# Cross-attention scores formed in both orientations, with keys and queries packed through DRAM

## The chip, the core and the metric

The program runs on one core of one Trainium2 chip. The metric is the device time in microseconds of one execution; a span is the time from the first to the last instruction in a profiled execution.

The engines are named as the profile names them: PE is TensorE (PEld its weight loads), DVE VectorE, ACT ScalarE, POOL GpSimd, SP SyncE, whose queue issues DMAs.

## What is computed

The reference is a two-layer decoder block on x of shape 16 x 100 x 256 (16 sequences, 100 rows): self-attention, cross-attention, a mixture of 8 experts, a gated recurrence, a masked cross-attention, a mixture of 16 experts, each followed by a residual sum and a layer norm. The change touches the two cross-attentions only. The second of them, in the reference's words:

```python
query = _split_heads(q @ wq + bq)
key = _split_heads(k @ wk + bk)
value = _split_heads(v @ wv + bv)
scale = 1.0 / np.sqrt(D_K).astype(np.float32)
scores = jnp.einsum('bhqd,bhkd->bhqk', query, key) * scale
scores = jnp.where(mask == 0, -jnp.inf, scores)
attn = jax.nn.softmax(scores, axis=-1)
out = jnp.einsum('bhqk,bhkd->bhqd', attn, value)
```

There are 16 heads of 16 dimensions, and each sequence attends to 361 keys of a context. The first cross-attention is the same without the mask.

## The kernel before

The stages run one after another, with a barrier of all engines between them. `cross_attention` is called twice: xa0 (no mask) and xa1 (with mask). Each call handles 16 sequences in a software pipeline; every engine runs its own instruction list in order, and semaphore waits (`need`) tie them together. One step of the pipeline has eight places p = 0 to 7, one for each pair of heads.

For one sequence the kernel does this:

- PE projects q with four-pass float32 products (L774: eight products on 100 columns). The weights are laid out so that each of four tiles of 128 rows holds four heads twice. DVE adds the bias (L927), ACT rounds to float32r (L886), POOL takes the remainder (L707) and masks both parts per head (L712, eight instructions).
- PE projects keys and values (L787, L797) as three float32r products for each operand pair (high by high, high by low, low by high). ACT and DVE write the keys' high part and remainder into the two halves of the rows of `kr` (L872, L970).
- For a pair of heads, `pair_scores` forms scores of 100 rows x 362 keys in two PSUM banks: two float32r products for each head (L747, L748), and in xa1 one bf16 product ahead of them that adds -1e30 where the mask is zero (L746). DVE takes the maximum of each row over the 361 keys (L977), ACT takes exp(score - maximum) into `pr` (L881), and `pair_transposes` turns the result with six PE transposes (L758) into `ps_t`. DVE and ACT copy the halves to `pT` (L917, L855), keys on partitions, which is what the product with the values needs (L813, 48 small products, where a column of ones yields the sum).
- L819, L824 and L829 turn, scale and project the output; DVE and POOL normalise it (L946 to L961, L699).

PSUM is full: four banks for scores (`ps_s`), two for turned probabilities (`ps_t`), one for projections (`ps_p`), one for outputs (`ps_o`). In the profile the prefixes xa0_ and xa1_ are both shown as xa_.

## Time and profile before

| | us |
|---|---|
| time before, median of 3 runs | 1834.34 (1829.51 to 1839.12) |
| span of the profiled execution | 1833.3 |
| PE busy in it | 1496.5 (82%) |
| DVE busy | 1049.2 (57%) |
| ACT busy | 804.2 (44%) |
| POOL busy | 864.7 (47%) |
| xa0, first instruction to last normalised tile | 359.8 |
| xa1, the same | 391.9 |

The span is the profiled execution's own measure, and stands 1.0 us under the median of the three runs. The first six lines come from the page and the times, the last two from a view of stretches. PE's busy time counts the whole life of each product, overlapped with the next, so the start of one product to the start of the next is what a product costs in a dense run.

### The profile page before, as it was taken

How to read it: one execution, taken by the hardware profiler on the slowest of the kernel's cores; microseconds unless marked ns; L12 is line 12 of the kernel's file. 1: busy time of each engine (PE TensorE's matmuls, PEld its weight loads, DVE VectorE, ACT ScalarE, POOL GpSimd, SP SyncE). 2: the span in 40 equal slices, each digit the busy share in tenths (PEclk: the TensorE clock that was granted, in tenths of full speed). 3: DMA queues.
4: the chain of work that ended last, by engine and by line, in shares of the span. 5: the costliest groups of instructions: out<-in, count | busy, mean ns of one | idle time of the engine just before them, and what ended most of it. 6: DMA issues, size and time to landing. Idle time of an engine off the chain costs nothing. (4 is left out here: it accounts for less than half of the span.)

```text
span 1833.3 us, 38957 instructions
## 1 busy us (share of the span) xinstructions
PE 1496.5 (82%) x12952; PEld 1321.0 (72%) x12953; DVE 1049.2 (57%) x2615; ACT 804.2 (44%) x1770; POOL 864.7 (47%) x789
## 2 busy tenths in 40 slices
PE   7999969999998308999999696999999995069940
PEld 6999859999997307878788585899999984036630
DVE  3666667777776303333334487677777772325546
ACT  2343437677765202222222495566666661124320
POOL 3444365566552175586650363655555521721236
PEclk9999989999999558999999898999999995559985
DMA  3111110110000525222200321111111106412223
GB/s 119 39 44 35 43 28 24 35 29 25 25 25 7 188 65 198 92 97 92 97 23 23 101 81 32 28 33 33 31 31 31 31 5 229 152 54 75 80 75 106
DMA packets 74124, 117.53 MB, mean 64 GB/s; under 512 B 12158, under 2 KB 67134, under 8 KB 72510
## 3 DMA queue, kind: packets, MB, share of 16 engines
q1 hardware_dynamic: 64994, 84.56, 14.8%
q0 software_dynamic: 9056, 32.02, 5.2%
q8 instruction: 41, 0.67, 0.2%
q14 instruction: 33, 0.27, 0.0%
HBM read 87.10 MB, written 29.43 MB: 64 GB/s over the span
## 5 line engine op out<-in xcount | busy, mean ns | idle before, releaser
L881 ACT ACTIVATE xa_pr<-xa_ps_s,xa_nmx 100x361 f32<-100x361 f32 x512 | 259.8, 559 | 131.0 <-DVE xa_nmx L977 129.5
L977 DVE TENSOR_REDUCE xa_nmx<-xa_ps_s 100x2 f32<-100x722 f32 x256 | 232.4, 908 | 73.9 <-PE xa_ps_s L748 71.8
L758 PE MATMUL xa_ps_t<-xa_w_ident,xa_pr 100*121 100x100 f32 x1536 | 213.2, 271 | 18.5 <-ACT xa_pT L855 15.5
L758 PEld LDWEIGHTS xa_ps_t<-xa_w_ident,xa_pr 100*121 100x121 f32 x1536 | 191.7, 185 | 33.0 <-ACT xa_pT L855 21.4
L747 PE MATMUL xa_ps_s<-xa_kr,xa_qm_hi 128*100 128x362 f32 x512 | 209.3, 409 | 3.7 <-DVE xa_kr L970 3.7
L748 PE MATMUL xa_ps_s<-xa_kr,xa_qm_lo 128*100 128x362 f32 x512 | 168.4, 329 | 0.0
L917 DVE COPY xa_pT<-xa_ps_t 121x300 f32<-121x300 f32 x256 | 119.0, 465 | 61.9 <-PE xa_ps_t L758 61.8
L699 POOL TENSOR_TENSOR xa_rstd<-xa_ve,xa_minus_half 100x1 f32<-100x1 f32 x32 | 17.6, 551 | 288.1 <-DVE xa_ve L957 288.1
L855 ACT ACTIVATE xa_pT<-xa_ps_t 121x300 f32<-121x300 f32 x256 | 107.4, 420 | 25.5 <-PE xa_ps_t L758 24.7
L1475 DVE TENSOR_TENSOR ff_h<-ff_ps_u,ff_rg 128x512 f32<-128x512 f32 x64 | 44.3, 692 | 123.9 <-PE ff_ps_u L1397 81.4
L1058 POOL TENSOR_TENSOR w_split<-w_raw,w_zero 128x6144 fp32r<-128x6144 f32 x7 | 73.0, 10428 | 85.7 <-DVEq L1491 85.7
L1181 POOL DMA_INDIRECT xs<-r_xa,r_slot x64 | 75.4, 1179 | 79.1 <-issue 79.1
L712 POOL TENSOR_TENSOR xa_qm_hi<-xa_qhi,xa_w_hm 128x400 fp32r<-128x400 f32 x128 | 109.6, 856 | 3.3 <-POOL xa_qlo L707 1.6
L712 POOL TENSOR_TENSOR xa_qm_lo<-xa_qlo,xa_w_hm 128x400 fp32r<-128x400 f32 x128 | 109.6, 856 | 0.0
L1427 PE MATMUL ff_ps_y<-w_split,ff_hT_hi 128*128 x256 | 98.4, 418 | 4.3 <-DVE ff_hT_lo L1479 2.5
L1452 ACT ACTIVATE ff_hT_hi<-ff_ps_h 128x512 fp32r<-128x512 f32 x64 | 38.3, 599 | 138.0 <-PE ff_ps_h L1406 138.0
L1060 POOL TENSOR_TENSOR w_split<-w_raw,w_split 128x6144 fp32r<-128x6144 f32 x7 | 94.3, 13468 | 0.5
L747 PEld LDWEIGHTS xa_ps_s<-xa_kr,xa_qm_hi 128*100 128x100 f32 x512 | 86.2, 168 | 9.2 <-POOL xa_qm_lo L712 3.9
L872 ACT ACTIVATE xa_kr<-xa_ps_p,xa_w_bk 64x362 fp32r<-64x362 f32 x120 | 67.0, 559 | 58.2 <-PE xa_ps_p L787 56.7
L1397 PE MATMUL ff_ps_g<-w_split,ff_xT_hi 128*128 x256 | 84.6, 412 | 5.1 <-POOL w_split L1060 3.8
L748 PEld LDWEIGHTS xa_ps_s<-xa_kr,xa_qm_lo 128*100 128x100 f32 x512 | 86.2, 168 | 0.2
L746 PE MATMUL xa_ps_s<-xa_mb,xa_maskid 100*100 100x362 bf16 x256 | 82.0, 320 | 5.0 <-DVE xa_mb L923 4.9
(295 smaller groups left out, 3970.3 us busy)
## 6 DMA issues: line engine op xcount, KB each, us to landing
w_raw<-in_ff_w POOLq DMA_DIRECT2D x6, 3072.0 KB, 10.6
xa_ctx<-in_ctxT SPq DMA_DIRECT2D x32, 361.0 KB, 3.7
ff_x<-xs SPq DMA_DIRECT2D x72, 128.0 KB, 2.0
ys<-ff_y SPq DMA_DIRECT2D x72, 128.0 KB, 1.7
w_w<-in_ff_w SPq DMA_DIRECT2D x2, 4096.0 KB
w_raw<-in_ff_w SPq DMA_DIRECT2D x2, 3072.0 KB, 20.7
xs<-sa_zeros SPq DMA_DIRECT2D x16, 320.0 KB, 3.4
w_gb<-in_ff_gb SPq DMA_DIRECT2D x1, 4096.0 KB
```

The lines of the kernel that those rows point to most:

```text
L712: done = pool.tensor_tensor(qm[n][nxt][:, t, :, :], part[:, t, :].unsqueeze(1).to_broadcast([P, QH, ROWS]), hm[:, :].unsqueeze(2).to_broad ...
L746: pe.matmul(bank, maskid[0:ROWS, 0:ROWS], mb[par][:, :], start=True, stop=False)
L747: pe.matmul(bank, qm[0][par][:, h // QH, h % QH, :], kr[par][:, h // QH, :], start=mask is None, stop=False)
L748: done = pe.matmul(bank, qm[1][par][:, h // QH, h % QH, :], kr[par][:, h // QH, :], start=False, stop=True)
L758: done = pe.transpose(ps_t[0:KTW, g, k * ROWS:(k + 1) * ROWS], pr[p % 4][:, g, k * KTW:(k + 1) * KTW], ident[0:ROWS, 0:ROWS])
L855: act.activation(pT[par][:, 2 * p + 1, :, :], ps_t[0:KTW, 1, 0:3 * ROWS].rearrange("p (k n) -> p k n", k=3), ACT.Copy).then_inc(pt_sb[p][1 ...
L881: done = act.activation(pr[p % 4][:, g, 0:KEYS], ps_s[0:ROWS, 2 * (p % 2) + g, 0:KEYS], ACT.Exp, bias=nmx[par][:, h:h + 1])
L917: dve.tensor_copy(pT[par][:, 2 * p, :, :], ps_t[0:KTW, 0, 0:3 * ROWS].rearrange("p (k n) -> p k n", k=3)).then_inc(pt_sb[p][0], 1)
L977: dve.tensor_reduce(nmx[par][:, 2 * p:2 * p + 2], ps_s[0:ROWS, 2 * (p % 2):2 * (p % 2) + 2, 0:KEYS], AX.X, ALU.max, negate=True).then_inc( ...
L1060: pool.tensor_tensor(lo, raw, hi, ALU.subtract).then_inc(ready, 1)
L1397: done = pe.matmul(bank[:, :], xT[nx][par][:, c, :], gu[:, at, nw, m, c, k * HALF:(k + 1) * HALF], start=c == 0 and nx == nw, stop=c == KC ...
L1427: pe.matmul(ps_y[:, :].rearrange("p (n d) -> p n d", n=2), hT[0][:, q, :], down[:, at_post, :, q, :], start=q == 0, stop=False)
```

## The change

Scores are now formed twice. `row_scores` forms 100 rows x 362 keys as before, but only for the maximum: one float32r product for each head. `column_scores` forms the same scores turned, keys on partitions and 400 columns (four heads x 100 rows) in a bank, and ACT writes exp of them straight to `pT`. No transposes of probabilities and no copies of them are left.

The operands for both lie in `qs` and `ks`: for each of eight groups of two heads, three strips of 32 contraction rows hold (q high, k high), (q high, k low) and (q low, k high). Each head fills 16 rows of a strip for its own columns, the rest are zero. Another 16 rows (96 to 111) hold ones in `ks` and, in `qs`, the negated maximum of each head in two parts, so that the turned product subtracts the maximum itself. Engines cannot move data between partitions in this way, so SP writes q and k to DRAM (`qd`, `kd`) and reads them back packed: six stores and twelve loads for each sequence. POOL splits q and k and spreads the maximum (`split_max`, `spread_max`); PE turns the maxima (`max_transpose`).

In xa1 a bf16 product adds the mask to the row scores and another, on a transposed copy of the mask, to the column scores.

The pipeline is deeper: at step i PE does the row scores of sequence i+1, the column scores of i, the outputs of i-1, the keys of i+2, the values of i+1 and q of i+3. All projections, the turned maxima among them, take turns in the one bank `ps_p`, where the kernel before used six banks for the first sequence's. The q projection has four products instead of eight.

PE, last places of a step of xa0, before. A row with x6 is six instructions; shapes are output rows x columns.

```order
L829 MATMUL xa_ps_o<-xa_w_wo,xa_oT 100x256 x2
L758 MATMUL xa_ps_t<-xa_w_ident,xa_pr 121x100 x6
L747 MATMUL xa_ps_s<-xa_kr,xa_qm_hi 100x362
L748 MATMUL xa_ps_s<-xa_kr,xa_qm_lo 100x362
L747 MATMUL xa_ps_s<-xa_kr,xa_qm_hi 100x362
L748 MATMUL xa_ps_s<-xa_kr,xa_qm_lo 100x362
L768 MATMUL xa_ps_p<-xa_w_ident,xa_x 128x100 x2
```

The same places (p = 6 and 7) now:

```order
L825 MATMUL xa_ps_s<-xa_ks,xa_qs 100x362 x2
L842 MATMUL xa_ps_t<-xa_qs,xa_ks 121x200 x4
L927 MATMUL xa_ps_o<-xa_w_ident,xa_o 128x100 x2
L893 MATMUL xa_ps_p<-xa_w_ident,xa_x 128x100 x2
L825 MATMUL xa_ps_s<-xa_ks,xa_qs 100x362 x2
L842 MATMUL xa_ps_t<-xa_qs,xa_ks 119x200 x2
L932 MATMUL xa_ps_o<-xa_w_wo,xa_oT 100x256 x2
L901 MATMUL xa_ps_p<-xa_xT,xa_w_wq 128x100 x4
```

Four score products of a pair became two row products and two or four turned products on 200 columns, and the transposes are gone.

SP's queue, one step of xa0, before (ISA and REGISTER_ALU rows are waits and their counters):

```order
L668 ISA
L668 DMA xa_x<-x 100x256
L670 ISA
L670 DMA xa_ctx<-in_ctxT 128x2x361
L62 REGISTER_ALU
L676 ISA
L676 DMA x<-xa_xo 100x256
```

And now:

```order
L687 DMA qd<-xa_q_hi 128x2x100
L687 DMA qd<-xa_q_lo 128x2x100
L673 DMA kd<-xa_k_hi 128x362
L673 DMA kd<-xa_k_lo 128x362
L673 DMA kd<-xa_k_hi 128x362
L673 DMA kd<-xa_k_lo 128x362
L692 DMA x<-xa_xo 100x256
L701 DMA xa_qs<-qd 16x8x100 x6
L680 DMA xa_ks<-kd 32x4x362 x3
L706 DMA xa_x<-x 100x256
L708 DMA xa_ctx<-in_ctxT 128x2x361
L680 DMA xa_ks<-kd 32x4x362 x3
```

The packing loads stand behind the store of the output tile, and the context (in xa1 also both mask copies) stands behind nine of the twelve packing loads.

```diff
@@ -586,26 +586,28 @@
+    GROUPS, PACK, ONES = HEADS // 2, 96, 16
+    QUAD = 4 * ROWS
+    UNITS = ((0, 1), (2,), (3, 4), (5,), (6, 7), (8,), (9, 10), (11,))
+    NU = 3 * QT
...
+    qs = [st.sb(f"qs{k}", [P, GROUPS, 2, ROWS], F32R) for k in ring]
+    ks = [st.sb(f"ks{k}", [P, GROUPS, KEYS_EVEN], F32R) for k in both]
...
+            def store_k(m, at):
+                j, k = at.i + 2, at.slot(2, 2)
+                need(sp, k_lo[m], j + 1)
+                for n in both:
+                    sp.dma_start(kd_rows[j, n, m], kp[n][m][:, :].bitcast(F32)).then_inc(k_stored[m][k], 16)
+
+            def pack_k(m, at):
+                j, k = at.i + 2, at.slot(2, 2)
+                need(sp, k_stored[m][k], whole(at, 2, 2, 2))
+                need(sp, s["st"], NU * (j - 2) + NU // 2 * (m + 1))
+                for r, n in enumerate(SOURCE[1]):
+                    sp.dma_start(ks[k][32 * r:32 * r + 32, 4 * m:4 * m + 4, :].bitcast(F32), kd_pack[j, n, m]).then_inc(k_landed[m][k], 16)
+
...
+                if at.on(2):
+                    need(sp, s["q_lo"], i + 3)
+                    for n in both:
+                        sp.dma_start(qd_rows[i + 2, n], qp[n][at.slot(2, 2)][:, :, :].bitcast(F32)).then_inc(q_stored[at.slot(2, 2)], 16)
+                    store_k(0, at)
+                    store_k(1, at)
+                if at.on(-2):
+                    need(sp, s["xo"], i - 1)
+                    sp.dma_start(x_out[i - 2], xo[at.slot(-2, 2)][:, :]).then_inc(stored[at.slot(-2, 2)], 16)
+                if at.on(2):
+                    need(sp, q_stored[at.slot(2, 2)], whole(at, 2, 2, 2))
+                    if isinstance(i, int) and i <= 1:
+                        sp.wait_ge(s["qs_set"], 6)
+                    need(sp, s["st"], NU * (i - 1))
+                    for b, n in enumerate(SOURCE[0]):
+                        for r in both:
+                            row = 32 * b + HD * r
+                            sp.dma_start(qs[at.slot(2)][row:row + HD, :, r, :].bitcast(F32), qd_pack[i + 2, n, r]).then_inc(q_landed[at.slot(2)], 16)
+                    pack_k(0, at)
+                if at.on(4) and not (isinstance(i, int) and i < -2):
+                    need(sp, s["xT_ps"], i + 3)
+                    need(sp, s["xb"], i + 3)
+                    sp.dma_start(x[at.slot(4, 2)][:, :], x_in[i + 4]).then_inc(x_landed[at.slot(4, 2)], 16)
+                    need(sp, s["cr_lo"], i + 3)
+                    sp.dma_start(ctx[at.slot(4, 2)][:, :, 0:KEYS], dram["ctxT"][i + 4]).then_inc(c_landed[at.slot(4, 2)], 16)
...
+                if at.on(2):
+                    pack_k(1, at)
+            pipeline(sp, SEQS, 4, 2, SEQS - 4, body, ring=4)
...
+            for t in qs:
+                pool.memset(t[0:PACK, :, :, :].bitcast(F32), 0.0).then_inc(s["qs_set"], 1)
+            for n, t in enumerate(ks):
+                pool.wait_ge(s["qs_set"], 4 + n)
+                pool.memset(t[PACK:PACK + ONES, :, :].bitcast(F32), 1.0).then_inc(s["qs_set"], 1)
+            pool.wait_ge(s["qs_set"], 6)
...
+            pool.tensor_scalar(wq[:, :, :], wq[:, :, :], HD ** -0.5, None, ALU.mult).then_inc(s["wq"], 1)
...
+            def spread_max(h, j, k):
+
+                need(pool, nzT_sb[h], j + 1)
+                if h == 0:
+                    need(pool, nz_sb[0], j + 1)
+                else:
+                    need(pool, k_lo[1], cap(j + 3))
+                    need(pool, s["rstd"], j - 1)
+                rows = slice(PACK, PACK + ONES)
+                pool.tensor_tensor(qs[k][rows, 4 * h:4 * h + 4, :, :].rearrange("p g r n -> p (g r) n"), nzT[h][rows, :].unsqueeze(1).to_broadcast([ONES, 8, ROWS]),
+                                   pick[rows, :].unsqueeze(2).to_broadcast([ONES, 8, ROWS]), ALU.mult).then_inc(shift[h], 1)
+                need(pool, shift[h], j + 1)
...
                 if at.on(0):
-                    need(pool, x_landed[par], landed(half))
+                    spread_max(1, i, at.slot(0))
...
+                    split_max(0, i + 1, at.slot(1, 2))
+                    if at.on(-3):
+                        need(pool, s["st"], NU * (i - 2))
+                    spread_max(0, i + 1, at.slot(1))
+                if at.on(3):
+                    need(pool, s["cr_hi"], i + 4)
+                    hi, lo = (cr[n][at.slot(3, 2)][:, :, :] for n in both)
+                    pool.tensor_tensor(lo, ctx[at.slot(3, 2)][:, :, :], hi, ALU.subtract).then_inc(s["cr_lo"], 1)
+            pipeline(pool, SEQS, 3, 2, 4, body, ring=4)
...
+            def row_scores(p, at):
+
+                j, k = at.i + 1, at.slot(1, 2)
                 if p == 0:
-                    for c in range(KC):
-                        need(pe, k_sb[c], i + 1)
...
+                need(pe, s["nmax"], GROUPS * j + p - 1)
...
+                for r in both:
+                    bank = ps_s[0:ROWS, 2 * (p % 2) + r, 0:KEYS_EVEN]
                     if mask is not None:
-                        need(pe, s["mb"], i + 1)
-
-                need(pe, probs[(p - 2) % NPAIR], i + 1 if p >= 2 else i)
+                        pe.matmul(bank, maskid[0:ROWS, 0:ROWS], mb[k][:, :], start=True, stop=False)
+                    done = pe.matmul(bank, qs[at.slot(1)][0:PACK, p, r, :], ks[k][0:PACK, p, :], start=mask is None, stop=True)
+                done.then_inc(s["scores"], 1)
+
+            def column_scores(u, at):
+
+                i, k = at.i, at.slot(0, 2)
+                t, c = u // 3, u % 3
+                k0, kn = c * KTW, key_rows(c)
+                if u % 6 == 0:
+                    need(pe, shift[u // 6], i + 1)
+                if u == 0 and mask is not None:
+                    need(pe, s["mbT"], i + 1)
+                need(pe, s["exp"], NU * i + u - 1)
+                bank = ps_t[0:kn, u % 2, 0:QUAD]
+                if mask is not None:
+                    pe.matmul(bank, maskid[0:kn, 0:kn], mbT[k][0:kn, c, :].unsqueeze(1).to_broadcast([kn, 4, ROWS]), start=True, stop=False)
                 for g in both:
-                    h = 2 * p + g
-                    bank = ps_s[0:ROWS, 2 * (p % 2) + g, 0:KEYS_EVEN]
-                    if mask is not None:
-                        pe.matmul(bank, maskid[0:ROWS, 0:ROWS], mb[par][:, :], start=True, stop=False)
-                    pe.matmul(bank, qm[0][par][:, h // QH, h % QH, :], kr[par][:, h // QH, :], start=mask is None, stop=False)
-                    done = pe.matmul(bank, qm[1][par][:, h // QH, h % QH, :], kr[par][:, h // QH, :], start=False, stop=True)
-                done.then_inc(scores[p], 1)
-
-            def pair_transposes(p, i):
-
-                need(pe, probs[p], i + 1)
-                for g in both:
-
-                    need(pe, pt_sb[(p - 1) % NPAIR][g], i + 1 if p >= 1 else i)
-                    for k in range(3):
-                        done = pe.transpose(ps_t[0:KTW, g, k * ROWS:(k + 1) * ROWS], pr[p % 4][:, g, k * KTW:(k + 1) * KTW], ident[0:ROWS, 0:ROWS])
-                    done.then_inc(pt[p][g], 1)
-
-            def pre_step(p, i, half, par):
-
-                nxt, nhalf = 1 - par, half + par
-                if p == 0:
-                    need(pe, x_landed[nxt], landed(nhalf))
-                    need(pe, v_sb[2], i + 1)
-                    for c in range(KC):
-                        done = pe.transpose(room("x", i)[:, c * ROWS:(c + 1) * ROWS], x[nxt][:, c * P:(c + 1) * P], ident[0:ROWS, 0:ROWS])
-                    done.then_inc(s["xT_ps"], 1)
-                if p == 1:
-                    need(pe, s["xT_sb"], i + 2)
-                    for t in range(QT):
-                        for c in range(KC):
-                            done = pe.matmul(room("q", i)[:, t * ROWS:(t + 1) * ROWS], wq[:, c, t, :], xT[:, c, :], start=c == 0, stop=c == KC - 1)
-                    done.then_inc(s["q_ps"], 1)
-                if p in (2, 4):
-                    m = (p - 2) // 2
-                    if m == 0:
-                        need(pe, s["cr_lo"], i + 2)
-                        if isinstance(i, int) and i == -1:
+                    done = pe.matmul(ps_t[0:kn, u % 2, g * 2 * ROWS:(g + 1) * 2 * ROWS], ks[k][0:PACK + ONES, 2 * t + g, k0:k0 + kn],
+                                     qs[at.slot(0)][0:PACK + ONES, 2 * t + g, :, :], start=mask is None, stop=mask is None or g == 1)
+                done.then_inc(s["st"], 1)
+
+            def max_transpose(h, j):
+
+                need(pe, nz_sb[h], j + 1)
+                pe.transpose(ps_p[0:ONES, 0:ROWS], nz[h][:, :], ident[0:ROWS, 0:ROWS]).then_inc(nz_ps[h], 1)
...
+                if p < 2 and at.on(2):
+                    if p == 0:
+                        need(pe, s["cr_lo"], i + 3)
+                        need(pe, s["q_sb"], i + 3)
...
+                        need(pe, k_ev[0], i + 3)
...
+                if p == 2 and at.on(0):
+                    need(pe, k_ev[1], cap(i + 3))
+                    need(pe, nzT_sb[0], i + 1)
+                    max_transpose(1, i)
...
+                if p == 5 and at.on(1):
+                    need(pe, v_sb[1], i + 2)
+                    max_transpose(0, i + 1)
...
+            def body(at):
+                for p in range(GROUPS):
+                    if at.on(1):
+                        row_scores(p, at)
+                    if at.on(0):
+                        for u in UNITS[p]:
+                            column_scores(u, at)
+                    if at.on(-1):
+                        outputs(p, at)
+                    project(p, at)
+            pipeline(pe, SEQS, 3, 2, 4, body, ring=4)
...
+                            kn = key_rows(c)
+                            need(act, s["st"], NU * i + u + 1)
+                            if u == 0:
+                                need(act, s["o_ps"], i - 1)
+                            act.activation(pT[at.slot(0, 2)][0:kn, 4 * t:4 * t + 4, c, :], ps_t[0:kn, u % 2, 0:QUAD].rearrange("p (h n) -> p h n", h=4),
+                                           ACT.Exp).then_inc(s["exp"], 1)
+                    if p < 2 and at.on(2):
+                        need(act, k_ps[p], i + 3)
+                        need(act, k_lo[p], i + 2)
+                        act.activation(kf[p][:, :], ps_p[:, 0:KEYS_EVEN], ACT.Identity, bias=bk[:, p:p + 1]).then_inc(k_ev[p], 1)
+                    if p == 2 and at.on(0):
+                        take_max(1, i)
...
+    t["pick_row"] = (np.arange(P)[:, None] % (HEADS // 2) == np.arange(HEADS // 2)[None, :]).astype(f32)
+    turned = np.ones((SEQS, 3 * KTW, ROWS), np.int32)
+    turned[:, 0:KEYS] = t["mask"].transpose(0, 2, 1)
+    t["maskT"] = turned.reshape(SEQS, 3, KTW, ROWS).transpose(0, 2, 1, 3)
```

## Rows read from the trace of the kernel before

**Rows 1.** Stretches of the two cross-attention stages: length, busy time of each engine, granted clock.

```profile
239.90:599.70 359.80, 335.53 (x3744) 318.46 (x3744) 271.76 (x520) 234.41 (x512) 194.01 (x216) 0.98 0.08 23
1132.20:1524.10 391.90, 374.38 (x4000) 352.83 (x4000) 277.46 (x536) 234.68 (x512) 194.11 (x219) 0.98 0.09 27
```

**Rows 2.** Timeline of POOL, one row for each sequence (start, length); two of each stage.

```profile
320.13 0.55 POOL L699 TENSOR_TENSOR xa_rstd<-xa_ve,xa_minus_half 100x1 f32<-100x1 f32 x1 [7.44 <-DVE xa_ve L957]
...
551.18 0.55 POOL L699 TENSOR_TENSOR xa_rstd<-xa_ve,xa_minus_half 100x1 f32<-100x1 f32 x1 [7.28 <-DVE xa_ve L957]
...
1218.00 0.56 POOL L699 TENSOR_TENSOR xa_rstd<-xa_ve,xa_minus_half 100x1 f32<-100x1 f32 x1 [9.31 <-DVE xa_ve L957]
...
1472.77 0.55 POOL L699 TENSOR_TENSOR xa_rstd<-xa_ve,xa_minus_half 100x1 f32<-100x1 f32 x1 [9.13 <-DVE xa_ve L957]
```

**Rows 3.** Stretch of one sequence of xa0: busy PE, PEld, DVE, ACT, POOL; clock.

```profile
404.13:425.31 21.18, 20.60 (x238) 19.77 (x237) 16.43 (x33) 14.82 (x33) 11.92 (x13) 1.00 0.11 27
```

**Rows 4.** Timeline of PE in one sequence of xa0 (start, length of the merged row).

```profile
424.77 1.84 PE L774 MATMUL xa_ps_p<-xa_xT,xa_w_wq 128*128 128x100 f32 x15
426.44 0.80 PE L758 MATMUL xa_ps_t<-xa_w_ident,xa_pr 100*121 100x100 f32 x6
427.02 0.38 PE L747 MATMUL xa_ps_s<-xa_kr,xa_qm_hi 128*100 128x362 f32 x1
...
427.73 0.33 PE L787 MATMUL xa_ps_p<-xa_cr_hi,xa_wkr_hi 128*128 128x362 f32 x1
...
437.41 0.56 PE L758 MATMUL xa_ps_t<-xa_w_ident,xa_pr 100*121 100x100 f32 x3 [0.57 <-ACT xa_pT L855]
...
438.46 0.28 PE L797 MATMUL xa_ps_p<-xa_wvr_hi,xa_cr_hi 128*121 128x256 f32 x1
438.57 0.28 PE L797 MATMUL xa_ps_p<-xa_wvr_hi,xa_cr_lo 128*121 128x256 f32 x1
...
442.07 1.02 PE L829 MATMUL xa_ps_o<-xa_w_wo,xa_oT 128*100 128x256 f32 x4
442.93 0.78 PE L758 MATMUL xa_ps_t<-xa_w_ident,xa_pr 100*121 100x100 f32 x6
```

**Rows 5.** Timeline of PE in xa1: start of one pair's scores, start of what follows.

```profile
1412.09 0.32 PE L746 MATMUL xa_ps_s<-xa_mb,xa_maskid 100*100 100x362 bf16 x1
...
1413.06 0.33 PE L787 MATMUL xa_ps_p<-xa_cr_hi,xa_wkr_hi 128*128 128x362 f32 x1
```

**Rows 6.** Groups by line of ACT, two sequences of xa0 (busy us, mean ns).

```profile
L881 ACT ACTIVATE xa_pr<-xa_ps_s,xa_nmx 100x361 f32<-100x361 f32 x33 | 16.8, 560 | 7.5 <-DVE xa_nmx L977 7.4
...
L866 ACT ACTIVATE xa_oT<-xa_ps_o 128x400 f32<-128x400 f32 x2 | 1.0, 500 | 0.0
```

**Rows 7.** Groups by line of DVE in the same two sequences.

```profile
L977 DVE TENSOR_REDUCE xa_nmx<-xa_ps_s 100x2 f32<-100x722 f32 x16 | 14.5, 907 | 2.9 <-PE xa_ps_s L748 2.7
```

**Rows 8.** Groups by line of POOL in the same two sequences.

```profile
L712 POOL TENSOR_TENSOR xa_qm_lo<-xa_qlo,xa_w_hm 128x400 fp32r<-128x400 f32 x8 | 6.9, 858 | 0.0
...
L722 POOL TENSOR_TENSOR xa_cr_lo<-xa_ctx,xa_cr_hi 128x724 fp32r<-128x724 f32 x2 | 3.5, 1736 | 0.2
```

**Rows 9.** Timeline of SP's queue in the same stretch (start, length of the issue).

```profile
406.07 0.56 SPq L670 DMA_DIRECT2D xa_ctx<-in_ctxT  x1
406.88 0.32 SPq L676 DMA_DIRECT2D x<-xa_xo  x1
```

**Rows 10.** DMA of those two sequences: packets, MB, share of 16 engines; KB, us to landing.

```profile
q1 hardware_dynamic: 984, 1.15, 10.1%
...
xa_ctx<-in_ctxT SPq DMA_DIRECT2D x2, 361.0 KB, 4.0
```

**Rows 11.** Groups by line of POOL, first 23 us of xa0.

```profile
L725 POOL MEMSET xa_pr<- 100x726 f32 x4 | 2.9, 768 | 0.0
```

**Rows 12.** Timeline of xa0: first score product; last sequence's value product and last normalisation.

```profile
253.82 0.16 PEld L747 LDWEIGHTS xa_ps_s<-xa_kr,xa_qm_hi 128*100 128x100 f32 x1 [3.88 <-POOL xa_qm_lo L712]
...
590.13 2.27 PE L813 MATMUL xa_ps_o<-xa_pT,xa_va 121*32 121x100 f32 x96 [0.56 <-DVE xa_pT L917]
...
599.31 0.41 DVE L961 TENSOR_SCALAR xa_xo<-xa_y,xa_mv,xa_rstd 100x256 f32<-100x256 f32 x1 [0.67 <-POOL xa_rstd L699]
```

441 lines of the change are left out of this document (226 added, 215 removed).

## The prediction

> **What bounds the kernel now.** I read the stretches of the stages first [rows 1]: the two cross-attentions take 359.8 and 391.9 us of the 1833.3, 41%. The change touches nothing else, so all that follows is about them. A sequence takes (551.18 - 320.13) / 11 = 21.0 us in xa0 and (1472.77 - 1218.00) / 11 = 23.2 us in xa1 [rows 2]. Sixteen of them are 336 and 371 us; the remaining 24 and 21 us are start and end. Within one sequence PE is busy 20.6 of 21.2 us at full clock, DVE 16.4, ACT 14.8, POOL 11.9 [rows 3]. So PE's instruction list sets the period, and the reader should count PE by starts, not by busy time: six transposes take 427.02 - 426.44 = 0.58 us, the four score products of a pair 0.71 us, a 256-column float32r product 0.11 to 0.12 us [rows 4]. In xa1 a pair takes 0.97 us because of two mask products [rows 5].
>
> **What goes from PE, per sequence of xa0.** 48 transposes: 8 x 0.58 = 4.6 us. Sixteen of 32 row products, at 0.71 / 4 = 0.18 us: 2.8 us. Half of the q projection, eight records at 1.67 / 15 = 0.11 us: 0.9 us. The one wait for the copy of a turned tile: 0.6 us [rows 4]. Together 8.9 us.
>
> **What comes to PE.** 24 turned products on 200 columns, and two small transposes of the maxima, 0.2 us. The trace has no float32r product on fewer than 256 columns, so I bound it. From below and as my value: a value product with 121 columns of weights, the same stationary width, costs 0.12 us at 256 columns [rows 4]; 24 x 0.12 = 2.9 us. From above: plain float32 costs 442.93 - 442.07 = 0.86 us for two products on 256 columns [rows 4], so 0.43 x 200 / 256 = 0.34 us each, 8.1 us in all, if so narrow a product loses the single pass. I take the lower end because shape, type and weights are those of its row and only the length differs; the other end is a rival. PE's own work falls from 21.0 to 21.0 - 8.9 + 3.1 = 15.2 us. A row on the weights: back-to-back transposes with 121 columns of weights start every 0.58 / 6 = 0.097 us [rows 4], so a shorter product would gain little under 0.1. The Trainium skill (TensorE: Matmul & The Clock Gate, LDWEIGHTS) puts a weight load at its columns over 1.2 GHz, 0.101 us here; by it the 24 products would cost 2.4 instead of 2.9 us, an estimate that agrees with the row.
>
> **The other engines.** ACT: 12 exps of 400 columns. An exp of 361 costs 0.56, a copy of 400 0.50 [rows 6], so about 0.6 each, 7.2 us, and with the copies some 11 us. DVE keeps eight maxima at 0.91 us [rows 7] and loses its eight copies and the key remainders: 11 us. POOL loses the head masking (8 x 0.86 us) and gains splits of q and k (about 3.9 us) and two `spread_max` of 800 columns, 2 x 1.7 by twice the 400-column row [rows 8]: 11 us. None of them reaches 15.2, but they share the one bank `ps_p` with PE, in turns. I laid one step out place by place with these durations. PE waits at four places: 0.2 us for ACT's evacuation of the first key half behind two exps, 0.45 us at `max_transpose(0)` for the values' evacuation on DVE behind a maximum, 0.3 us at the last turned unit, and 0.55 us for `oT2`, which on ACT stands behind a context cast and two exps. That is 1.5 us: the period of xa0 becomes 16.7 us.
>
> **xa1.** The 16 row masks stay (8 x 0.26 = 2.1 us, [rows 4, 5]). Twelve turned masks on 400 columns come: 0.13 us for 362 makes 0.15, and I allow 0.17 for the change of operand: 2.0 us. PE's work is 15.2 + 2.1 + 2.0 = 19.3 us. The longer places cover part of the waits; 1.0 us stays: 20.3 us.
>
> **SP and DMA.** A step issues 20 DMAs in xa0 where it issued three. An issue takes 0.32 to 0.56 us [rows 9], so about 8 us of SP's time, in a period of 16.7. 3016 packets move where 492 did; at 10.1% x 16 x 42.0 / 984 = 0.069 us of one engine each [rows 10] that is 208 us on 16 engines, 13.0 us or 78% of the period. The order matters: the store of the output tile waits for `xo` on DVE, 8.8 us into the step, then come six q loads and three key loads, issued by 12.5. A context load of 361 KB lands 4.0 us after its issue [rows 10]. So the keys for the next row scores land near 16.0 to 16.5, against a need at 16.7. I cost the packing at nothing, hidden by PE's work, with under 1 us to spare; without that cover every us of lateness is a us of period. In xa1 both mask copies stand behind these nine loads; they land near 18, DVE has waited for them since about 15, and q's evacuation ends about when PE needs it, at 1.5 us of the next step. The q packets are 400 bytes. The Trainium skill (DMA: Bandwidth & Descriptors, Specifications) says that transfers under 512 bytes are done by read-modify-write and miss line rate; if that doubled the cost of the 1280 q packets, an estimate by the page, DMA would be busy over the whole step. No row here prices a 400-byte store, and this counts toward the second rival.
>
> **Start and end of a stage.** POOL first clears `qs` and `ks`: 1600 columns four times and 2896 twice, at 0.768 us for 726 columns [rows 11]: 12.9 us, and only then scales the q weights. Then q, keys, splits, the trip through DRAM (about 5 us for store, receipt and load) put the first row scores at 30 us after the stage's start, where the first score stood at 13.9 us [rows 12]. Step -1 waits for the second sequence's trip: 15 us more. So 45 us until step 0. From there 13 full steps, three steps without the projections or row scores of sequences that don't exist (37 us in xa0, 49 in xa1), and the last outputs in 10 us, as before (590.1 to 599.7, [rows 12]).
> xa0: 45 + 13 x 16.7 + 37 + 10 = 309 us against 359.8. xa1: 45 + 13 x 20.3 + 49 + 10 = 368 us against 391.9. Sum 75 us less: span 1758 us. The median stands 1 us over the span, so 1759, given as 1760.
>
> **Rivals.**
> *Narrow products run in four passes.* The place is `column_scores`; each of 24 products costs 0.34 instead of 0.12, 5.2 us more per sequence. Periods 20.7 and 24.7 us, stages 45 + 269 + 50 + 10 = 374 and 45 + 321 + 62 + 10 = 438: 60 us more than now, 1894 us. This is the case on the slower side. For it: every float32r product of this trace has 256 columns or more, while 100-column ones are plain float32. Against it: at 362 and 256 columns the cost falls in proportion (0.165 and 0.117). It decides from 0.23 us a product on: with the longer start, periods above some 19.0 and 22.6 us lose (each us of period is 32 us over both stages, 75 / 32 = 2.3).
> *The packed data arrive late.* If nine loads need 1.5 us more than laid out (more us per packet, or a dearer issue), `row_scores` at p = 0 waits in xa0 and DVE's mask conversion holds up q in xa1. Periods 18.2 and 22.3: 333 + 399 us, 20 us less than now, 1814 us. For it: 78% of the DMA engines' time and the thin margin; against it: 1.15 MB took only 10.1%, so bandwidth is there.
> *The gain is eaten.* Unforeseen turns on `ps_p`, or spreads on 16 partitions dearer than twice the row, add 2.3 us per step: no measurable change, about 1834.
> That the transposes would not go is excluded by the instruction order.
>
> **Chances and range.** Forecast (1735 to 1790) 0.42; late data (to 1825) 0.17; eaten 0.07; four passes (1850 to 1930) 0.34, half of it over 1894. A measurement tells 0.5%, 9 us. Faster 0.58, same 0.07, slower 0.35. To leave out no more than 2 in 10 the range must reach from 1735 to 1896; the likeliest case alone has 1735 to 1790.
>
> **What would show it.** The start-to-start time of the turned products: 0.12 or 0.34 us. Periods of 16.7 and 20.3 between POOL's `rstd` rows. PE's idle time ahead of `row_scores`: none, or DMA into `ks`. DVE's idle time ahead of the mask conversion. The first row score 30 us into a stage. The forecast is wrong if DVE or POOL is busier than PE, or if PE's clock drops in the steady part because of its new waits.

## The result, and the profile after

The changed kernel takes 1853.2 us, median of four runs (1847.6 to 1856.4), against 1832.1 us of the kernel before (1829.5 to 1839.1) beside it: ratio 1.0103, 95% interval 1.0084 to 1.0122. Forecast were 1760 us and, as the likeliest sign, faster. The changed kernel is slower by 1%. The profiled execution has a span of 1849.7 us.

Totals first: rows of the page of the changed kernel.

```profile
PE 1395.6 (75%) x11672; PEld 1203.1 (65%) x11673; DVE 866.0 (47%) x2247; ACT 616.5 (33%) x1386; POOL 867.3 (47%) x861
```

PE, DVE and ACT all have 100 to 190 us less to do than before, and the whole takes 20 us more. So the time went into waiting, and into products at a lower granted clock. The stretches of the two stages, with the columns of [rows 1]:

```profile
241.10:571.40 330.30, 269.09 (x3008) 239.56 (x3008) 180.32 (x328) 138.66 (x320) 194.53 (x252) 0.90 0.58 140
1104.20:1548.00 443.80, 346.34 (x3456) 316.50 (x3456) 185.34 (x360) 143.26 (x320) 196.11 (x255) 0.87 0.47 115
```

xa0 gained 29.5 us (330.3 against 359.8), xa1 lost 51.9 (443.8 against 391.9). Between them nothing moved: 532.8 us against 532.5. The part behind xa1, which no kernel here changes, took 301.7 us against 309.2; over the twelve profiled executions of this document it took 301 to 309 us, so a few us of a total belong to the execution and not to the change. The pace, from POOL's timeline as in [rows 2]; nine steps lie between the first two rows, eight between the last two:

```profile
326.51 0.56 POOL L787 TENSOR_TENSOR xa_rstd<-xa_ve,xa_minus_half 100x1 f32<-100x1 f32 x1
...
486.39 0.55 POOL L787 TENSOR_TENSOR xa_rstd<-xa_ve,xa_minus_half 100x1 f32<-100x1 f32 x1
...
1214.65 0.57 POOL L787 TENSOR_TENSOR xa_rstd<-xa_ve,xa_minus_half 100x1 f32<-100x1 f32 x1
...
1418.63 0.56 POOL L787 TENSOR_TENSOR xa_rstd<-xa_ve,xa_minus_half 100x1 f32<-100x1 f32 x1
```

159.88 / 9 = 17.8 us in xa0 (forecast 16.7) and 203.98 / 8 = 25.5 us in xa1 (forecast 20.3). The step of xa1 is where the forecast broke.

**xa0.** PE's timeline, two pieces of one step:

```profile
402.65 0.57 PE L842 MATMUL xa_ps_t<-xa_qs,xa_ks 112*121 112x200 f32 x4
403.06 0.60 PE L922 MATMUL xa_ps_o<-xa_w_ident,xa_oT 128*100 128x128 f32 x4
...
410.37 0.57 PE L825 MATMUL xa_ps_s<-xa_ks,xa_qs 96*100 96x362 f32 x2 [0.79 <-DMA xa_ks<-kd]
```

Four products on 200 columns take 403.06 - 402.65 = 0.41 us, 0.10 each: they run in one pass, like their 256-column neighbours. The second row to read is the last one: the next row scores wait for the packed keys. Over eight steps that wait reads, in the view of waits:

```profile
PE xa_ps_s L825 <- DMA xa_ks<-kd: 10.0, 8, 1.7
```

10.0 us in eight steps, 1.25 each, where the step is 1.1 us over the forecast.

**xa1.** One step, first SP's queue, then DVE, then PE (start, length of each).

```profile
1373.19 0.33 SPq L692 DMA_DIRECT2D x<-xa_xo  x1
1373.62 2.68 SPq L701 DMA_DIRECT2D xa_qs<-qd  x6
1376.40 1.33 SPq L680 DMA_DIRECT2D xa_ks<-kd  x3
1377.83 0.32 SPq L706 DMA_DIRECT2D xa_x<-x  x1
1378.19 0.55 SPq L708 DMA_DIRECT2D xa_ctx<-in_ctxT  x1
1378.78 0.53 SPq L711 DMA_DIRECT2D xa_mk<-in_mask  x1
...
1390.06 0.38 SPq L687 DMA_DIRECT2D qd<-xa_q_hi  x1
...
1400.41 0.33 SPq L692 DMA_DIRECT2D x<-xa_xo  x1
...
1405.99 0.53 SPq L711 DMA_DIRECT2D xa_mk<-in_mask  x1
```

```profile
1376.79 0.91 DVE L1021 TENSOR_REDUCE xa_nmx<-xa_ps_s 100x2 f32<-100x722 f32 x1 [0.22 <-PE xa_ps_s L825]
1385.93 0.35 DVE L1073 TENSOR_SCALAR xa_mb<-xa_mk 100x361 bf16<-100x361 int32 x1 [8.23 <-DMA xa_mk<-in_mask]
1386.20 0.90 DVE L1021 TENSOR_REDUCE xa_nmx<-xa_ps_s 100x2 f32<-100x722 f32 x1
...
1388.39 0.36 DVE L1095 TENSOR_TENSOR xa_q<-xa_ps_p,xa_w_bq 128x200 f32<-128x200 f32 x1
...
1399.85 0.53 DVE L1066 TENSOR_SCALAR xa_xo<-xa_y,xa_mv,xa_rstd 100x256 f32<-100x256 f32 x1
...
1410.77 0.35 DVE L1073 TENSOR_SCALAR xa_mb<-xa_mk 100x361 bf16<-100x361 int32 x1 [5.85 <-DMA xa_mk<-in_mask]
```

```profile
1380.77 1.03 PE L901 MATMUL xa_ps_p<-xa_xT,xa_w_wq 128*128 128x100 f32 x8
1387.15 0.54 PE L824 MATMUL xa_ps_s<-xa_mb,xa_maskid 100*100 100x362 bf16 x1 [5.35 <-DVE xa_nmx L1021]
...
1393.40 0.34 PE L863 MATMUL xa_ps_p<-xa_cr_hi,xa_wkr_hi 128*128 128x362 f32 x1
```

The mask copy is issued at 1378.78, behind the nine loads and behind 461 KB of x and context, and DVE can convert it at 1385.93, 7.15 us later. DVE has stood there for 8.2 us. (This step has the longest wait: over the steps between 1200 and 1400 us the median from issue to conversion is 5.2 us, and in the next step it is 4.8.) Behind the conversion in DVE's list are the last two row maxima (L1021 at 1386.20 and one more), and the next row scores reuse the banks that these read. The next row scores also need the converted mask itself (`need(pe, s["mb"], j + 1)`; L824 reads it). So PE, done with its step at 1381.8, stands until 1387.15; without the maximum in between it could have started at the end of the conversion, 0.9 us sooner.

This delay comes back to the copy. DVE's `q` is late (1388.39), and with it SP's next q store (1390.06). The output tile is late too: it stands in DVE's list behind the row maximum of place 3, and so behind PE's places 0 to 2 and the row scores of place 3, which take from 1387.15 to 1399. The key stores have gone out by 1397.9, so it is the output store that SP waits for last, until 1400.41. The nine loads stand behind it, and the next mask copy (1405.99) behind them. That closes a loop of four parts: conversion to output tile 13.9 us, output store 0.55, to the mask copy's issue 5.6, to the conversion 5.2 (medians of eight steps). The first half of PE's list lies in the loop, the second half does not. In seven steps (view of waits, us in total, times, longest):

```profile
DVE xa_mb L1073 <- DMA xa_mk<-in_mask: 48.2, 7, 8.2
...
PE xa_ps_s L824 <- DVE xa_nmx L1021: 28.2, 7, 5.3
```

And the wait has a second price. The two stretches, PE's wait and what follows it (busy PE, PEld, DVE, ACT, POOL; then the granted clock):

```profile
1381.80:1387.15 5.35, 0.00 (x1) 0.00 (x0) 1.22 (x3) 0.00 (x0) 0.00 (x0) 0.93 0.76 155
1387.15:1393.40 6.25, 6.25 (x23) 5.72 (x24) 3.38 (x10) 1.57 (x3) 2.32 (x5) 0.52 0.14 37
```

After 5.35 us without work PE got a granted clock of 0.52, which is nearly all at its 1.2 GHz level, over the stretch of 6.25 us. The Trainium skill (TensorE: Matmul & The Clock Gate, Part 1: The HAM clock gate (the "warmup" mystery)) says that 1.2 GHz is the array's clock by default and when it is idle, and that activity raises it; the trace agrees. In the eight steps from 1257 to 1443 us PE waited 2.9 to 5.35 us, and the 6.2 us behind each wait had a mean granted clock of 0.51 to 0.73.

**The start.** POOL in the first microseconds of xa0, then PE's first row score:

```profile
241.13 6.10 POOL L723 MEMSET xa_qs<- 96x1600 f32 x4 [3.57 <-POOLq L152]
247.29 5.07 POOL L726 MEMSET xa_ks<- 16x2896 f32 x2
...
252.68 1.52 POOL L733 TENSOR_SCALAR xa_w_wq<-xa_w_wq 128x512 f32<-128x512 f32 x1
```

```profile
273.29 0.90 PE L825 MATMUL xa_ps_s<-xa_ks,xa_qs 96*100 96x362 f32 x2 [7.39 <-DMA xa_ks<-kd]
```

The first row score starts 32 us into the stage, 30 were forecast. The clearing took 11.2 us, 12.9 were forecast.

### The profile page after: what moved, and what is told of

It reads as the page before. It is cut to its first block and busy times, and to the rows that moved or that the text cites. A ratio compares the mean times of both kernels' runs of the same rounds, so it can differ in the third digit from the quotient of the medians.

```text
span 1849.7 us, 36406 instructions
## 1 busy us (share of the span) xinstructions
PE 1395.6 (75%) x11672; PEld 1203.1 (65%) x11673; DVE 866.0 (47%) x2247; ACT 616.5 (33%) x1386; POOL 867.3 (47%) x861
## 5 line engine op out<-in xcount | busy, mean ns | idle before, releaser
L1021 DVE TENSOR_REDUCE xa_nmx<-xa_ps_s 100x2 f32<-100x722 f32 x256 | 230.4, 906 | 188.6 <-PE xa_ps_s L825 186.9
L970 ACT ACTIVATE xa_pT<-xa_ps_t 121x400 f32<-121x400 f32 (+1 forms) x384 | 180.8, 502 | 285.9 <-PE xa_ps_t L842 285.4
L825 PE MATMUL xa_ps_s<-xa_ks,xa_qs 96*100 96x362 f32 x512 | 179.9, 426 | 27.7 <-DMA xa_ks<-kd 17.4
L842 PE MATMUL xa_ps_t<-xa_qs,xa_ks 112*121 112x200 f32 (+1 forms) x768 | 161.8, 319 | 5.3 <-ACT xa_pT L970 2.6
L759 POOL TENSOR_TENSOR xa_qs<-xa_nzT,xa_w_pick 16x800 fp32r<-16x800 f32 x64 | 97.4, 1522 | 138.8 <-ACT xa_nzT L955 136.2
L842 PEld LDWEIGHTS xa_ps_t<-xa_qs,xa_ks 112*121 112x121 f32 (+1 forms) x768 | 135.2, 197 | 16.5 <-ACT xa_pT L970 8.6
L824 PE MATMUL xa_ps_s<-xa_mb,xa_maskid 100*100 100x362 bf16 x256 | 89.2, 349 | 73.3 <-DVE xa_nmx L1021 62.2
L825 PEld LDWEIGHTS xa_ps_s<-xa_ks,xa_qs 96*100 96x100 f32 x512 | 85.5, 181 | 38.6 <-issue 30.3
L768 POOL TENSOR_TENSOR xa_k_hi<-xa_kf,xa_zero 128x362 fp32r<-128x362 f32 x64 | 50.5, 790 | 83.0 <-ACT xa_kf L975 82.8
L824 PEld LDWEIGHTS xa_ps_s<-xa_mb,xa_maskid 100*100 100x100 bf16 x256 | 35.3, 138 | 76.5 <-issue 43.5
L1505 PE MATMUL ff_ps_u<-w_split,ff_xT_hi 128*128 x256 | 81.9, 401 | 0.0
L916 PE MATMUL xa_ps_o<-xa_pT,xa_va 121*32 121x100 f32 (+1 forms) x3072 | 75.0, 254 | 1.2 <-DVE xa_y L1048 1.2
L1536 PE MATMUL ff_ps_y<-w_split,ff_hT_lo 128*128 x256 | 71.8, 280 | 0.0
```

The costliest lines, as they stand in the source:

```text
L759: pool.tensor_tensor(qs[k][rows, 4 * h:4 * h + 4, :, :].rearrange("p g r n -> p (g r) n"), nzT[h][rows, :].unsqueeze(1).to_broadcast([ONES ...
L824: pe.matmul(bank, maskid[0:ROWS, 0:ROWS], mb[k][:, :], start=True, stop=False)
L825: done = pe.matmul(bank, qs[at.slot(1)][0:PACK, p, r, :], ks[k][0:PACK, p, :], start=mask is None, stop=True)
L842: done = pe.matmul(ps_t[0:kn, u % 2, g * 2 * ROWS:(g + 1) * 2 * ROWS], ks[k][0:PACK + ONES, 2 * t + g, k0:k0 + kn], qs[at.slot(0)][0:PACK ...
L916: done = pe.matmul(ps_o[g * VW:(g + 1) * VW, j * ROWS:(j + 1) * ROWS], va[prv][0:kn, k, h, :], pT[prv][0:kn, h, k, :], start=k == 0, stop= ...
L970: act.activation(pT[at.slot(0, 2)][0:kn, 4 * t:4 * t + 4, c, :], ps_t[0:kn, u % 2, 0:QUAD].rearrange("p (h n) -> p h n", h=4), ACT.Exp).th ...
```

## The experiments

My theory after the result: the order of SP's list, not PE's work as a whole and not the DMA engines' throughput, makes both periods longer than forecast. The table is made from timelines of each run's profiled execution. A stage is counted from the first weight split on DVE to the end of the last normalisation; the period is the median of the first eleven distances between POOL's `rstd` rows. All times in us.

| kernel | xa0 | period | xa1 | period | median of runs |
|---|---|---|---|---|---|
| before | 359.7 | 21.0 | 391.8 | 23.2 | 1832.1 |
| changed | 330.2 | 17.7 | 443.8 | 24.7 | 1853.2 |
| masks first | 329.8 | 17.2 | 359.0 | 19.2 | 1766.2 |
| no mask | 329.2 | 17.2 | 330.4 | 17.2 | 1737.7 |
| q loads early | 311.7 | 16.1 | 386.1 | 20.2 | 1777.6 |
| shorter start | 320.2 | 17.6 | 435.4 | 25.5 | 1834.1 |
| no mask products | 331.9 | 17.3 | 426.6 | 24.0 | 1836.1 |
| masks before context | 328.5 | 17.4 | 405.8 | 22.5 | 1809.8 |
| masks and q early | 317.3 | 16.1 | 355.1 | 19.1 | 1742.4 |
| all three moves | 296.0 | 16.1 | 345.2 | 19.1 | 1721.4 |
| changed, with fillers | 331.8 | 17.3 | 442.1 | 23.7 | 1851.0 |
| all three, with fillers | 297.9 | 16.1 | 410.1 | 23.3 | 1790.6 |

(In the changed kernel's xa1 the steps vary from 23.6 to 27.2 us; the 25.5 above is a mean of eight, the 24.7 here the median of eleven. The median of runs and the stages are of different executions: the profiled one of the shorter start took 1841.9 us.)

Where the mask copy is late, a step of xa1 can be taken apart along the loop. Medians over the 8 to 10 steps that begin between 1200 and 1400 us, in us (medians of parts need not add up to that of the step):

| kernel | step | conversion to output tile | to its store | to the mask copy's issue | to the conversion |
|---|---|---|---|---|---|
| changed | 25.4 | 13.9 | 0.55 | 5.6 | 5.2 |
| q loads early | 20.2 | 11.6 | 0.9 | 2.8 | 4.7 |
| masks before context | 22.0 | 11.7 | 0.55 | 4.7 | 4.0 |
| no mask products | 24.0 | 11.5 | 0.9 | 5.8 | 5.6 |
| changed, with fillers | 24.0 | 11.8 | 0.55 | 5.7 | 5.3 |

### Masks first

```diff
             def body(at):
                 i = at.i
+                if at.on(2) and mask is not None:
+                    need(sp, s["mb"], i + 1)
+                    sp.dma_start(mk[at.slot(2, 2)][:, :], mask[0][i + 2])...
+                    need(sp, s["mbT"], i + 1)
+                    sp.dma_start(mkT[at.slot(2, 2)][:, :, :], mask[1][i + 2])...
                 if at.on(2):
                     need(sp, s["q_lo"], i + 3)
...
-                if at.on(2) and mask is not None:
-                    need(sp, s["mb"], i + 1)
-                    sp.dma_start(mk[at.slot(2, 2)][:, :], mask[0][i + 2])...
...
```

> Both mask copies of xa1 are issued at the start of SP's step instead of behind the nine loads; nothing else changes. Theory: the 6.9 us a step that DVE waits for the mask copy are the cause of xa1's 25.5 us period, so they go, and with them the slow-clock products behind the wait. PE's list and the packed keys are next: period 20.3 to 21.5, xa1 about 443.8 - 16 x 4.1 = 378 us, the whole 1787. Rival 1, the DMA engines are the cause (the packed keys then arrive late instead): DVE's wait goes but PE waits for xa_ks as long, period 23.5 or more, 1820 or more. Rival 2, the 28 mask products and the clock are the cause: period stays over 25, about 1850.

Measured: 1766.2 us, ratio to the kernel before 0.9644 (0.9628 to 0.9660). xa1 fell from 443.8 to 359.0 us. DVE in one step of xa1, and a stretch of 140 us:

```profile
1363.66 0.91 DVE L1021 TENSOR_REDUCE xa_nmx<-xa_ps_s 100x2 f32<-100x722 f32 x1 [0.22 <-PE xa_ps_s L825]
1364.49 0.34 DVE L1073 TENSOR_SCALAR xa_mb<-xa_mk 100x361 bf16<-100x361 int32 x1
1364.76 0.91 DVE L1021 TENSOR_REDUCE xa_nmx<-xa_ps_s 100x2 f32<-100x722 f32 x1
```

```profile
1200.00:1340.00 140.00, 135.50 (x1518) 126.57 (x1517) 87.08 (x155) 62.25 (x142) 80.17 (x106) 0.99 0.64 163
```

The conversion follows the maximum at once. PE is busy 135.5 of 140 us at a clock of 0.99; in the same stretch of the changed kernel it was

```profile
1200.00:1340.00 140.00, 119.30 (x1167) 110.43 (x1166) 63.91 (x128) 50.88 (x114) 63.23 (x84) 0.90 0.54 133
```

at 0.90. The DMA engines move more per us than before (share 0.64 against 0.54) and hold nobody up, which speaks against rival 1; the products are all there, which speaks against rival 2. I had expected 378 us for the stage. It went to 359 because the period is 19.2, not 20.3 to 21.5: the wait for the packed keys does not appear in xa1, where the longer step covers their landing.

### No mask at all

> Leaves out the mask of xa1 altogether (copies, conversions and products), so xa1 does the same work as xa0. Theory: xa1 then takes what xa0 takes, 330 us with a period of 17.8, the whole 1740 us; the difference to the run with the masks first is what the 28 mask products and two conversions cost on PE's path, expected 3 to 4 us a step. If xa1 has another hindrance beside the masks it stays above 350 us, the whole above 1760.

```diff
-        cross_attention(nc, dram, "xa1", early[1], x4, x5, kd, qd, (dram["mask"], dram["maskT"]))
+        cross_attention(nc, dram, "xa1", early[1], x4, x5, kd, qd)
```

Measured: xa1 330.4 us beside 329.2 of xa0, the whole 1737.7. The kernel leaves the mask out of the result; the masks are all that sets the two stages apart. With their copies in time they cost 359.0 - 330.4 = 29 us, 2.0 us a step, where 3 to 4 were expected; in the changed kernel they cost 113 us. The 4 us of PE work that they bring show as 2 in the period, in part because in the stage without them PE waits 1.1 us for the packed keys. With both moves on SP, where that wait is gone, they show as 3.0 (19.1 against 16.1, below).

### q loads early

```diff
                     store_k(0, at)
+                    need(sp, q_stored[at.slot(2, 2)], whole(at, 2, 2, 2))
...
+                            sp.dma_start(qs[at.slot(2)][row:row + HD, :, r, :]..., qd_pack[i + 2, n, r])...
                     store_k(1, at)
                 if at.on(-2):
                     need(sp, s["xo"], i - 1)
                     sp.dma_start(x_out[i - 2], ...)
                 if at.on(2):
-                    need(sp, q_stored[at.slot(2, 2)], whole(at, 2, 2, 2))
...
-                            sp.dma_start(qs[at.slot(2)][row:row + HD, :, r, :]..., qd_pack[i + 2, n, r])...
                     pack_k(0, at)
```

> The six q loads move on SP from behind the output store to between the two key stores, where SP waits for POOL; the key loads and the mask copies then stand 2.7 us earlier in SP's list. Theory (SP's order makes the data late): the first three key loads are issued as soon as the sixth turned unit is done, 0.8 us earlier than now; PE's wait of 1.25 us for xa_ks in xa0 falls to 0.4 or less, period 17.8 to 17.0, xa0 318 us. In xa1 the mask copy is issued up to 2.7 us earlier, period 25.5 to 23, xa1 404 us; the whole 1801. Rival (the DMA engines' throughput makes them late): landing times stretch, xa0 and xa1 change by less than 5 us each, the whole 1845 or more.

Measured: 1777.6 us, ratio 0.9727 (0.9692 to 0.9762), where 1801 was expected. xa0 fell to 311.7 us with a period of 16.1, a little under the forecast of the prediction (16.7); PE's wait for `xa_ks` was 1.1 us in 120 us of xa0, once. SP's queue in xa1, then DVE's conversion:

```profile
1339.95 3.88 SPq L696 DMA_DIRECT2D xa_qs<-qd  x6
1343.88 0.43 SPq L673 DMA_DIRECT2D kd<-xa_k_hi  x1
...
1344.83 0.39 SPq L700 DMA_DIRECT2D x<-xa_xo  x1
1345.31 1.27 SPq L680 DMA_DIRECT2D xa_ks<-kd  x3
...
1347.63 0.53 SPq L711 DMA_DIRECT2D xa_mk<-in_mask  x1
```

```profile
1352.41 0.35 DVE L1073 TENSOR_SCALAR xa_mb<-xa_mk 100x361 bf16<-100x361 int32 x1 [3.62 <-DMA xa_mk<-in_mask]
```

From the output store to the mask copy are now 2.8 us, 5.6 before. DVE still waits, 3.6 us, and the period fell by 4.5 us (expected 2.5), more than the copy was moved. By the table of the loop the copy also lands 0.5 us sooner after its issue, and the way from the conversion to the output tile is 2.3 us shorter. In that part PE's clock is the likely reason: it was granted 0.99 over 1200 to 1340 us instead of 0.90. PE's own wait is now under 4 us and mostly under 1; behind waits of 0.7 to 1.9 us the 6 us stretch had a clock of 1.00, behind the one of 3.7 us 0.72.

### Masks before the context load

The same mask lines, placed just ahead of the x load instead of just behind the context load.

> The two mask copies of xa1 are issued just ahead of the x and context loads instead of just behind them: 1.0 us earlier in SP's list, and 461 KB less stand before them on the DMA engines. Theory (the copy waits on the DMA engines behind what was queued before it): it lands 2 to 4 us after its issue instead of 7, DVE's wait falls from 6.9 to 3 us or less a step, period 21 to 22.5, xa1 375 to 400 us, the whole 1784 to 1809. Rival (the time between issue and landing belongs to the copy itself, 100 rows of 1444 bytes): DVE's wait falls by the 1.0 us of issue alone, period 24 or more, 1830 or more.

Measured: 1809.8 us, ratio 0.9866 (0.9833 to 0.9899). SP's queue and DVE in one step:

```profile
1345.77 0.36 SPq L705 DMA_DIRECT2D xa_mk<-in_mask  x1
```

```profile
1349.60 0.35 DVE L1073 TENSOR_SCALAR xa_mb<-xa_mk 100x361 bf16<-100x361 int32 x1 [3.90 <-DMA xa_mk<-in_mask]
...
1352.70 0.32 DVE L1077 TENSOR_SCALAR xa_mbT<-xa_mkT 121x300 bf16<-121x300 int32 x1 [1.93 <-DMA xa_mkT<-in_maskT]
```

The copy is there 3.8 us after its issue. The medians are 4.0 us here and 5.2 with the x and context loads ahead, so 1.2 us of the landing time belonged to those two loads. (The 7.15 us of the step shown above was the longest of the sixteen.) The Trainium skill (DMA: Bandwidth & Descriptors, Queues, rings and completion order) says that each DMA engine takes the descriptors of one queue in order; a copy that lands sooner with less ahead of it agrees. The larger share, 4.0 us, stayed: most of the time between issue and conversion was not those two loads, and whether it is the copy's own or that of the nine loads ahead is open. DVE's wait fell to 30.7 / 7 = 4.4 us, not to 3, and in the step shown the second copy has a wait of its own. In the median the way from the conversion to the output tile is shorter here too, 11.7 against 13.9 us. The stage, 405.8 us, is just outside what I had given (375 to 400). Ahead of the two loads the mask copies were worth 38 us in this stage, at the front of the step 85.

### No mask products

```diff
-                    if mask is not None:
-                        pe.matmul(bank, maskid[0:ROWS, 0:ROWS], mb[k][:, :], start=True, stop=False)
...
-                if mask is not None:
-                    pe.matmul(bank, maskid[0:kn, 0:kn], mbT[k]..., start=True, stop=False)
```

> Leaves out the 28 mask products of a sequence of xa1 on PE, but copies and converts the masks as the changed kernel does, behind the nine loads. Theory (the late copy closes a loop over DVE's conversion, q's evacuation, POOL's split, SP's stores and the copy of the next step): the period is set by that loop and hardly by PE, so it stays at 24 us or more, xa1 above 415 us, the whole above 1825. Rival (PE's own work and its clock set it, the wait only fills a gap): period falls by the products' 4 us to 21.5, xa1 380 us, the whole 1790 or less.

Measured: 1836.1 us (median of ten), xa1 426.6 us with a period of 24.0, as the theory has it. The kernel leaves the mask out of the scores and still copies and converts it, and PE still waits for the conversion. View of waits over seven steps:

```profile
DVE xa_mb L1069 <- DMA xa_mk<-in_mask: 57.1, 7, 9.2
...
PE xa_ps_s L823 <- DVE xa_nmx L1017: 40.0, 7, 6.8
```

PE has 4 us a step less to do, and DVE's wait grew from 6.9 to 8.2 us, PE's from 4.0 to 5.7. PE's whole list is not what sets the period of the changed kernel; the loop over the mask copy is. The products of the first half of the list do lie in the loop, and that part fell from 13.9 to 11.5 us; the other parts took some of this back, and the step is 1.4 us shorter, not 4. The expectation had led the loop over `q`, POOL's split and SP's stores; the rows above lead it over the output tile.

### Fillers in PE's gap

```diff
                     project(p, at)
+                if mask is not None and at.on(1) and at.on(0):
+                    need(pe, s["exp"], NU * at.i + NU - 1)
+                    for n in range(90):
+                        pe.matmul(ps_t[0:ROWS, 0, 0:112], maskid[0:ROWS, 0:ROWS], mb[at.slot(1, 2)][:, 0:112], start=True, stop=True)
```

> The changed kernel, with 90 bf16 products of 112 columns that nobody reads, at the end of each PE step of xa1: about 90 x 0.05 = 4.5 us of work at full clock, in the place where PE waits 5.4 us for DVE. Theory (PE's granted clock falls to its lower level through that wait, and the 2.6 us that the next stretch loses by it lie inside the loop): the fillers keep the clock at 1.00, that stretch takes 3.7 instead of 6.25 us, and the period falls from 25.5 to 23 to 24, xa1 to 405 to 425 us, the whole 1815 to 1835, with more work on PE. Rival 1 (the slow stretch is not in the loop, DVE's wait for the mask copy only grows by what PE gains): period and time stay, 1848 to 1858. Rival 2 (PE's own work sets the period after all): each step grows by 4.5 us, the whole 1910 or more.

> The same 90 fillers in the kernel with all three moves, where PE has no gap left in xa1. Theory: PE is the bound there, so each of the 15 steps with fillers grows by the 4.5 us: period 23.5, xa1 some 410 us, the whole 1721 + 65 = 1786. Rival (another engine or the DMA is next to bound, with slack hidden in PE's overlapped records): period 21.5 or less, the whole under 1760.

In the changed kernel the time stayed: 1851.0 us, ratio 1.0094 (1.0074 to 1.0114), xa1 442.1. In the kernel with all three moves it rose by 69 us to 1790.6 (two runs), period 23.3. The fillers of one step of the first of the two, and its stretch:

```profile
1328.27 4.59 PE L948 MATMUL xa_ps_t<-xa_mb,xa_maskid 100*100 100x112 bf16 x90
```

```profile
1200.00:1340.00 140.00, 138.55 (x1782) 131.60 (x1784) 66.36 (x131) 52.65 (x119) 67.53 (x90) 1.00 0.55 137
```

The second result is plain: where PE has no gap, 90 x 0.05 us cost what they are, 4.2 us a step. The first is mixed. The clock stayed at 1.00 and most periods were 23.2 to 23.9 us, as expected, though PE had 4.5 us more to do, and the way from the conversion to the output tile fell from 13.9 to 11.8 us; so the clock's fall had cost about 2 us within the loop. But 23.3 is also what PE's list with the fillers needs (the second run), so how far the period would fall by the clock alone stays open. And the total was not 1815 to 1835: with single steps of 30.9 and 26.7 us, one of them with 5.3 us in which PE waited for nothing that the profile shows, the eleven steps together are only 6 us shorter, and the start and end of the stage, which have fillers too, are 5 us longer. A step of this kind stands in the other run as well (29.2 us).

### Shorter start, and all three

POOL scales the q weights first. DVE clears `qs` (behind its first q evacuation, with `va`), POOL sets the ones rows of `ks` behind the first key splits.

> At the start of both stages POOL scales the q weights at once; the clearing of qs goes to DVE behind the first q evacuation, that of the ones rows of ks to POOL behind the first key splits. Theory: POOL's 11.2 us of memsets stand at the head of the chain to the first row score; without them it starts 21 instead of 32 us after the stage's start and each stage is 10 to 11 us shorter: the whole 1832. Rival: the key splits and the trip through DRAM set the start anyway, 3 us a stage, the whole 1847.

Measured: 1834.1 us (median of ten, 1825.5 to 1843.6). POOL's and PE's first rows of xa0:

```profile
241.63 1.57 POOL L727 TENSOR_SCALAR xa_w_wq<-xa_w_wq 128x512 f32<-128x512 f32 x1
```

```profile
261.92 0.90 PE L825 MATMUL xa_ps_s<-xa_ks,xa_qs 96*100 96x362 f32 x2 [6.88 <-DMA xa_ks<-kd]
```

The first row score starts 20.5 us into the stage instead of 32; xa0 is 10.0 and xa1 8.4 us shorter. The memsets had been at the head of the chain.

> Both moves on SP: masks at the start of the step, q loads between the key stores. Theory: xa0 as in the run with the q loads early, 312 us; in xa1 neither masks nor keys are late, and the period is that of PE's list, 19.0 as with the masks first alone, since no wait for xa_ks was left there: 355 to 359 us. The whole 1745 to 1750. Rival: the two moves compete for SP or the DMA engines, and the whole stays over 1755.

> Both moves on SP and the shorter start. Theory: the start gives another 10 us in xa0 and 8 in xa1 over the run with both moves: 1727 to 1732. Rival: with the data early the start is hidden in part by work that then waits for other things, and the gain is under 12 us: over 1735.

Both moves on SP gave 1742.4 us, ratio 0.9507 (0.9487 to 0.9526), a little under the expected 1745 to 1750; xa0 was 317 in this execution, not 312, with two steps of 19 us. With the start they gave **1721.4 us, ratio 0.9403 (0.9381 to 0.9425)**: 6% less than the kernel before, 7% less than the changed one, and a little better than the expected 1727 to 1732. Its stretch in xa1:

```profile
1200.00:1340.00 140.00, 136.53 (x1525) 127.76 (x1523) 86.22 (x156) 63.68 (x146) 81.16 (x107) 0.99 0.66 167
```

PE is busy 136.5 of 140 us at full clock, with the DMA engines at 0.66. That is the state which the prediction had taken for granted.

## Why the prediction was wrong, by its own steps

- **PE's work per sequence: right.** A turned product of 200 columns costs 0.10 us, not 0.34. The rival of four passes (chance 0.34, 1894 us) did not occur; it carried nearly all of the forecast's chance of slower. Once the data came in time the periods were 16.1 and 19.1 us, 0.6 and 1.2 under the forecast of 16.7 and 20.3: 24 products at 0.10 instead of 0.12 us are 0.5 of it, and PE's small waits on `ps_p` were counted a little too dear.
- **Packed keys, "at nothing, with under 1 us to spare": missed.** They cost 1.25 us a step in xa0. That margin was smaller than the error of the layout that it came from. The run with the q loads early (one wait of 1.1 us in 120) shows that SP's order was the reason: the nine loads waited behind an output store that waits for DVE.
- **The DMA engines' time: right.** 13.0 us a step were forecast. A stretch of one step of xa0 in the changed kernel, its last but one number the DMA share:

```profile
343.00:361.00 18.00, 15.85 (x187) 14.50 (x186) 10.78 (x20) 8.56 (x20) 11.24 (x15) 0.94 0.70 175
```

That is 0.70 x 18.0 = 12.6 us, with the q packets of 400 bytes in it at the price per packet of [rows 10]; the doubling that the prediction had weighed for them is not there.

- **Masks in xa1, costed at nothing: the step that failed.** The prediction had the order right (both copies behind the nine loads, landing near 18, DVE waiting since about 15) and then asked only whether q's evacuation would be in time. It did not ask who else waits for DVE's conversion: the next row scores, which need the converted mask and also the banks of the last row maxima behind it. Nor that these delays come back to the copy itself, since the loads in front of it stand behind a store of what DVE computes. The 3 us of that sentence were 6.9 us of DVE's wait and 4.0 of PE's, and the step of xa1 took 25.5 us, not 20.3. Masks first took 85 us off. That this gives 1766, near the 1760 forecast, is in part luck: xa0 was then still 21 us over its forecast and xa1 9 us under. How much of PE's wait the maxima add to the direct need of the mask was read from one step (0.9 us); no run separates the two.
- **The landing time of the copy** was taken from a context load of 4.0 us with only the x load of 100 KB just ahead. Behind the nine loads and 461 KB more the mask copy took 5.2 us in the median (4.7 to 7.15), ahead of the 461 KB 4.0.
- **The clock.** "If PE's clock drops in the steady part because of its new waits" was named as something that would make the forecast wrong, and given no price. It did: granted 0.52 for 6.25 us after a wait of 5.35. With the masks first the same piece of the step, from the first row score of a sequence to the second group of key products, took 3.7 us (1349.40 to 1353.05) at a clock of 1.00. This is the step with the longest wait; by the run with fillers the clock was worth about 2 us in the loop's median step.
- **The rival "the packed data arrive late"** was the right mechanism at both places that it named. Its sizes were 18.2 and 22.3 us a step, measured were 17.8 and 25.5: right in xa0; in xa1 it knew neither PE's wait for the conversion, nor the closed loop, nor the clock, and so it ended 39 us below what was measured, and on the wrong side of the kernel before.
- **The start** was right in xa0: 30 us forecast, 32 measured. In xa1 it was 35.6 us, where the first row score waited for the mask conversion. That it could be had for 20 was not seen.

In sums: of the 93 us between forecast and result, xa0 was short by 21 (1.1 us in each of 13 steps, the rest at both ends) and xa1 by 76 (5.2 us in each of 13 steps, 68; most of the rest at its start, in that first row score). These are 97; outside the two stages this execution took 6 us less than that of the kernel before.

Two things stay untested. No run issued the mask copies or the packing loads from another engine's queue. And the text ahead says that engines cannot move data between partitions in this way; that is wider than anything shown. PE's transposes of both kernels move data between partitions (L758 of the kernel before turns 100 rows into 121), and no run tried a packing without DRAM.

## What to carry to other kernels

When a queue issues in one order for everything, lay out its whole list, and for each wait in it ask who is behind: an engine that waits for a small load holds up every instruction behind it in its own list and everyone who needs its result, and if one of those feeds a store ahead of the same load in the next step, the delay feeds itself. Put loads whose buffers have long been free at the front of the step, ahead of stores that wait for results. A cover of less than a microsecond, found by adding a dozen durations, is no cover: give it a price. Where a wait of several microseconds falls on PE, price the slower clock after it as well.

## What was not expected of the hardware

- A copy of 141 KB took 4.0 us from issue to use in the median with nine packed loads ahead of it, and 5.2 us (once 7.15) with the x and context loads, 461 KB, ahead as well: those two cost it 1.2 us.
- The stretch after a 5.35 us gap of PE took 6.25 us where it takes 3.7 at full clock. So of the cost of this wait, the longest, about a third was in the clock. With waits of mostly under 1 us (q loads early) the granted clock stayed at 0.99.
- Some 3700 packets in 19.1 us, 1637 of them under 512 bytes (all three moves, xa1), held up nobody once they were issued in a good order: over 1200 to 1340 us the DMA engines' share was 0.66 and PE was busy for 97.5%.
